# Unread TensorE products behind the sums of a Sinkhorn routing stage

## What was changed

A helper `unread(n)` issues n products of two constant matrices (a row of counting numbers and an upper triangle, both bf16, 128 x 128, the second repeated four times to 512 columns) into bank 3, which nobody reads before an expert tile starts a new sum in it. Seven are issued behind the sum of each of the first 19 rounds, 20 behind the last, 10 behind the ranks and 10 behind the tile table. The wait for the constants moves ahead of the rounds.

```diff
+UNREAD_BANK = 3
+UNREAD_ROUND, UNREAD_PICK, UNREAD_RANK, UNREAD_TABLE = 7, 20, 10, 10
...
+            def unread(n):
+                for _ in range(n):
+                    pe.matmul(PS[:, UNREAD_BANK, :].rearrange("p (a c) -> p a c", a=QT), irowb[:],
+                              upperb[:].unsqueeze(1).to_broadcast([P, QT, P]), start=True, stop=True)
+
             pe.wait_ge(s["sk_ones"], 1)
+            pe.wait_ge(s["consts_made"], 7)
             for it in range(SINK):
...
                 pe.wait_ge(s["sk_part_sum"], it + 1)
                 pe.matmul(PS[:, 0, P + E1:P + 2 * E1], onesm[:], scol[:, 5, :], start=True, stop=True).then_inc(s["sk_col_sum"], 1)
-
-            pe.wait_ge(s["consts_made"], 7)
+                unread(UNREAD_ROUND if it < SINK - 1 else UNREAD_PICK)
+
             pe.wait_ge(s["picked"], 1)
...
             last.then_inc(s["ranked"], 1)
+            unread(UNREAD_RANK)
             pe.wait_ge(s["tiles_made"], 3)
...
             last.then_inc(s["tile_table_ps"], 1)
+            unread(UNREAD_TABLE)
```

## The computation

```python
def _sinkhorn(cost, n_iters=20, epsilon=0.05):
    la = cost / epsilon
    for _ in range(n_iters):
        la = la - logsumexp(la, axis=-1, keepdims=True)   # over 8 experts
        la = la - logsumexp(la, axis=-2, keepdims=True)   # over 2048 tokens
    return jnp.exp(la)

logits = xf @ gate_W.T
pi = _sinkhorn(-logits)
_, top_idx = jax.lax.top_k(pi, 2)
y = down(silu(gate(xf)) * up(xf))            # for each expert
out = sum(y[top_idx[:, k], n] * pi[:, k:k + 1] for k in range(2))
```

## Where the time went without the edit

| | |
|---|---|
| time, median of 3 runs | 824.59 us (820.13 to 828.25) |
| span of the profiled execution | 827.3 us |
| TensorE matmul busy | 614.7 us (74%), 4155 instructions |
| VectorE busy | 566.2 us (68%) |
| chain that ended last, by engine | PE 39%, DVE 34%, ACT 8%, DMA 6%, issue 6% |

### Its profile

The page is one execution under the profiler, slowest core; times in us unless marked ns, Lnnn a source line. Parts: engine busy times, 40 slices in busy tenths (PEclk is TensorE's granted clock), DMA queues, the critical chain, the costliest instruction groups (busy, mean ns, idle before and its releaser), DMA issues.

```text
span 827.3 us, 14329 instructions
## 1 busy us (share of the span) xinstructions
PE 614.7 (74%) x4155; PEld 410.4 (50%) x4155; DVE 566.2 (68%) x1563; ACT 446.1 (54%) x966; POOL 412.2 (50%) x438
## 2 busy tenths in 40 slices
PE   3598888778789777998987787778722215999991
PEld 1244344334334377988984343445221114888880
DVE  2768979879898786778856586968266665444443
ACT  2296887786778659767752444345310012555542
POOL 3416537376858562554545677854300004666741
PEclk9999999889989879999998999999855555999996
DMA  6488998556769584555746101000120000111216
GB/s 170 156 298 281 297 320 295 211 176 217 234 211 303 158 237 129 163 191 161 190 113 245 32 23 39 23 1 13 24 104 2 0 0 26 46 45 46 51 31 163
DMA packets 98613, 112.22 MB, mean 136 GB/s; under 512 B 12197, under 2 KB 81642, under 8 KB 98154
## 3 DMA queue, kind: packets, MB, share of 16 engines
q1 hardware_dynamic: 71850, 86.25, 32.3%
q0 software_dynamic: 7168, 15.61, 6.4%
q10 hardware_dynamic: 19520, 9.44, 4.0%
HBM read 84.19 MB, written 24.44 MB: 131 GB/s over the span
## 4 chain that ended last, share of the span: by engine, by line
PE 39%; DVE 34%; ACT 8%; DMA 6%; issue 6%; SPq 3%; POOL 2%; DVEq 1%; ACTq 0%; POOLq 0%
PE PS L2350 4%; PE PS L2163 4%; DMA oh<-index 4%; DVE NMp L1576 4%; PE PS L2326 3%; PE PS L2331 3%; PE PS L2176 3%; DVE oh L1477 2%; PE PS L2341 2%; PE PS L2235 2%; PE PS L2233 2%; PE PS L2278 1%; PE PS L2147 1%; DVE pk L1512 1%; DVE xn L1160 1%
## 5 line engine op out<-in xcount | busy, mean ns | idle before, releaser
L704 POOL DMA_INDIRECT yb<-ys,yrow x64 | 62.8, 981 | 56.4 <-PE PS L2163 21.7
L652 POOL DMA_INDIRECT xs<-xn,row x64 | 70.7, 1105 | 38.5 <-DVE row L1338 20.6
L795 POOL DMA_INDIRECT xg<-xrows,tok x39 | 37.5, 961 | 103.8 <-issue 103.5
L2046 PE MATMUL PS<-oh,T 128*128 128x512 bf16 x240 | 69.9, 402 | 15.6 <-ACT oh L943 15.2
L1477 DVE TENSOR_SCALAR oh<-oh,pcol 128x2048 bf16<-128x2048 bf16 x80 | 65.3, 816 | 18.8 <-DMA oh<-index 17.4
L2051 PE MATMUL PS<-oh,T 128*32 128x512 bf16 x960 | 70.9, 404 | 0.0
L2163 PE MATMUL PS<-xT,wgu 128*96 128x128 f32 x512 | 70.6, 284 | 0.0
L942 ACT ACTIVATE oh<-oh,pcol 128x512 bf16<-128x512 bf16 x80 | 57.7, 721 | 14.8 <-DMA oh<-index 14.8
L2163 PEld LDWEIGHTS PS<-xT,wgu 128*96 128x96 f32 x512 | 63.5, 172 | 0.0
L2060 PE MATMUL PS<-ident,gs 128*128 128x128 f32 x320 | 54.5, 295 | 11.0 <-ACT vv L964 10.6
L943 ACT ACTIVATE oh<-oh,pcol 128x512 bf16<-128x512 bf16 x80 | 57.8, 722 | 2.6
(11 more groups left out here) (413 smaller groups left out, 1631.9 us busy)
## 6 DMA issues: line engine op xcount, KB each, us to landing
oh<-index SPq DMA_DIRECT2D x80, 512.0 KB, 4.0
oh<-index SPq DMA_DIRECT2D x80, 128.0 KB, 5.2
x<-xs SPq DMA_DIRECT2D x128, 64.0 KB
ys<-y ACTq DMA_DIRECT2D x64, 128.0 KB
w<-in_w SPq DMA_DIRECT2D x8, 384.0 KB, 5.5
xs<-nil SPq DMA_DIRECT2D x7, 320.0 KB
xs<-nil SPq DMA_DIRECT2D x32, 64.0 KB
wg1r<-in_wg SPq DMA_DIRECT2D x1, 2048.0 KB, 8.4
```

The costliest lines, as they stand in the source:

```text
L652: pool.indirect_dma_start(xs[:], bass.IndirectOffsetOnAxis(ap=row0[:, QT * b + t, k:k + 1], axis=0), xn1[:, b % 2, t, :], None).then_inc(s ...
L704: pool.indirect_dma_start(yb[:, b % 2, t, k, :], None, ys[b // 2][:], bass.IndirectOffsetOnAxis(ap=yrow0[:, QT * b + t, k:k + 1], axis=0))\
L2046: pe.matmul(o, T2[:, b % 2, p, n // NK, :], oh[:, slot, GH, :], start=(p == 0), stop=False, skip_group_check=True)
```

## On the chip

Change in run time: -0.89%.

| | before | changed |
|---|---|---|
| time, median of 17 runs each | 825.85 us (820.13 to 832.62) | 818.96 us (815.72 to 829.66) |
| ratio to the kernel before | | 0.9911 [0.9884, 0.9938] |
| span of the profiled execution | 827.3 us | 821.4 us |
| TensorE matmul busy | 614.7 us | 645.8 us |
| VectorE busy | 566.2 us | 561.2 us |

So the stretches of the traces are read beside the ratios.

The account below looks back on a forecast made before the run. It took a chain of small steps, with TensorE at half clock once a round, to bound the stretch. Gains of 5.7, 0.5 and 2.2 us make 8.4; less 1.5 to 2 leaves 6.8: 818 us, range 812 to 824.

Parts of the forecast that it names:

- That the clock would rise and what it would cost to wait for it: Rounds of the routing: two rounds until the clock rises, 2.4 us, less what returns; seven products at half clock take 3.3 us.
- The sums: Sum over partitions in each round: nineteen at 0.30 instead of 0.60 us give 5.7 us.
- The ranks: Sixteen products after the rounds, 0.94 us before: the faster clock gives about 0.5 us.
- The first expert tiles: Start of the expert tiles: 0.70 and 0.60 us on two rows, about as much again on their neighbours, 2.2 us.
- Relapses: Within the routing: perhaps one fall of the clock, as rounds taking a maximum leave longer breaks; inside the 1.5 to 2 us deduction.
- what is taken off them: Deduction from the 8.4 us of gains, for the wait until the clock rises and perhaps one relapse: 1.5 to 2 us.
- The strongest way to the other side: Rounds: clock falls again or never stays up, nearly every round waits 1.2 us; about 840 us; slower by over 1%: 0.06.
- the queue of 20 outlasting the picking: Before the ranks: 20 unread products, 9.3 us at half clock, outlast the 5.6 us of picking.

## Afterwards

### Why the prediction was right, and which of its terms were not

The main cause is TensorE's clock. In the kernel before, the granted clock is 0.50 (1.2 GHz) through the whole routing; with seven unread products of 512 columns behind each sum it is 1.00 (2.4 GHz) from the third round on. The small product that every round waits for takes 0.39 instead of 0.60 us, and the 20 rounds take 50.99 instead of 54.50 us from first to last sum. The same number of unread products in the same places, but of 32 columns, left the clock at 0.50, the sum at 0.60 us and the rounds at 54.49 us: it is the clock and not a filled queue. Nor is it the shorter idle time before a sum: in the changed kernel a sum that followed unread products without a break, at clock 0.50, took 0.60 us, and one that came after a break of 2.03 us, at clock 1.00, took 0.39 us. The mean granted clock of whole launches says the same beyond the single traces: 0.915 to 0.941 in the 17 of the changed kernel, 0.867 to 0.897 in the 29 of the kernel before that were timed with the experiments, and 0.872 to 0.890 in the 12 with 32 columns.

The prediction gave 818 us, and 818.96 us was measured, 0.9911 [0.9884, 0.9938] of the time before. The traces put 5.63 us into the routing (87.41 to 81.78 us, first sum to fourth expert tile). The interval allows 5.1 to 9.6 us (0.0062 and 0.0116 of 825.85), so the routing can be the whole of it; whether anything outside it changed isn't shown. Term by term:

- **That the clock would rise and what it would cost to wait for it.** It was right that the clock rises. It was said that two rounds pass until it does, each held back 1.2 us because seven products at half clock (put at 3.3 us) outlast the break. Seven took 3.15 us, but the first lot falls into round 1, which takes a maximum and has a break of 3.02 us after a sum of 0.60 us, and during the second lot the clock rose, so that it took 2.34 us. The first three sums start 3.63 and 2.63 us apart, against 3.62 and 2.56 us before. The ramp cost under 0.1 us; the sum had taken off 1.6 us for it and for a relapse together.
- **The sums.** Halving all 0.60 us was the mistake: the pair of products takes 0.39 us at the doubled clock, so a sum gives 0.21 us and not 0.30. Seventeen at the full clock give 3.5 us, from the first to the last, where 5.7 had been put. A term that was read off streaming products (0.70 us for three of 512 columns at the full clock, 1.42 at half) was applied to one of 8 columns. That few columns gain little is seen in the products of the ranks, in bf16, before and after (line, shape, busy time and mean ns of one):

```profile
L2287 PE MATMUL PS<-pickb,onesb 128*128 128x128 bf16 x1 | 0.3, 314 | 0.0
L2287 PE MATMUL PS<-pickb,onesb 128*128 128x8 bf16 x1 | 0.2, 168 | 0.0
...
L2295 PE MATMUL PS<-pickb,onesb 128*128 128x128 bf16 x1 | 0.2, 219 | 0.0
L2295 PE MATMUL PS<-pickb,onesb 128*128 128x8 bf16 x1 | 0.2, 166 | 0.0
```

  The Trainium skill, "TensorE: Matmul & The Clock Gate", section Single matmul latency, puts the fixed part of an isolated bf16 product at about the same wall time at either clock. The bf16 product of 8 columns agrees (168 and 166 ns); the pair of float32 products with their two weight loads (0.50 us before, 0.30 us after) took a third less, so for it the rule doesn't hold.
- **The ranks.** Predicted 0.5 us. From the ranks to the table it took 7.47 instead of 7.89 us, 0.4 us. This hangs on the 20 products behind the last sum: without them it took 7.91 us. Another 0.3 us, for which the prediction had no term, lies between the last sum and the ranks (5.73 instead of 6.04 us), where the last sum too runs at the full clock. What the ten products behind the ranks give was not run apart; the clock fell before the table in spite of them.
- **The first expert tiles.** Predicted 2.2 us (0.7 and 0.6 us on two rows "and about as much again", which would make 2.6), measured 1.4 us (18.98 to 17.59 us from the table to the fourth tile). With the lot behind the table alone it was 1.9 us. Most of the difference lies between the second and the third tile (2.34 us against 1.93): in the changed kernel's trace the turn of the fourth tile, which TensorE does just ahead of the third tile's products, waits for gathered tokens that by the profile came 3.90 us after the gather was issued, where the median gather took 2.5 us. With the table's lot alone, at the full clock too, there was no such wait. Why this gather was late isn't shown:

```profile
690.87 3.90 DMA xg<-xrows,tok
...
694.80 0.14 PEld L2313 LDWEIGHTS PS<-ident,xg 128*128 128x128 f32 x1 [0.32 <-DMA xg<-xrows,tok]
```

- **Relapses.** One was allowed for. In the changed kernel's trace the clock falls once within the routing, between ranks and table, and that costs little: the table's products wait for VectorE's masks. In the kernel with 28 instead of 10 products behind the ranks, one execution in all, it also fell under the 20 products of the picking, which took 6.16 instead of 4.48 us, and in the first expert tile; together these two cost 1.6 us. The rounds ahead were the same, so the place of a fall isn't set by the program alone. The Trainium skill, "TensorE: Matmul & The Clock Gate", section Part 1: The HAM clock gate, says that the chip's monitor runs free of the kernel and that the point at which the clock rises shifts from run to run. For the rise the traces agree: the second lot of seven, under which it came, took 2.34 us in the changed kernel, 1.94 with the rounds' lots alone and 1.76 with the 28 products. That a fall shifts too is what the two traces show; that it also does so between launches of the changed kernel is likely but wasn't observed.

So the errors went against each other: the gains were put 3.1 us too high (2.2 on the sums, 0.8 on the tiles, 0.1 on the ranks), against 0.3 us that was left out, and what is taken off them about 1.5 us too high. Together they gave 6.8 us, where the traces show 5.6 in the routing and the medians differ by 6.9. The mechanism was right; that the forecast came within 1 us of the median is luck. The gains can be had apart. With the rounds' lots alone the routing was 3.63 us shorter and the kernel took 821.09 us (0.994 [0.9905, 0.9975]); with the table's lot alone it was 1.93 us shorter (0.9965 [0.9918, 1.0012]). That the two make 5.56 of the 5.63 us of the full change is in part chance: the full change also gains 0.4 us on the ranks and loses 0.5 on the tiles, mostly by the late gather. The strongest way to the other side, a clock that keeps falling so that the lots stand in the way of the sums, did not come about in the rounds of any of the three traces that have lots of seven products of 512 columns. A piece of it, the queue of 20 outlasting the picking, came in the one with the 28 products and cost 0.5 us.

### What to carry to other kernels

Where TensorE gives one small product per round to a chain on another engine, look at the granted clock of that stretch: at 1.2 GHz the product costs more, and unread products behind it can raise the clock. Here seven of 512 columns did and seven of 32 did not; nothing between was run. They fit the break at the full clock with room to spare (1.67 us, which leaves TensorE idle for another 0.51 us in each round of 2.43); what happens without that room was not run. Price the gain by how much the small product itself changes (0.60 to 0.39 us here), not by half of it, and count what comes right after the quiet stretch: ten products in a wait of 4.4 us gave the first expert tiles 1.4 and 1.9 us in two traces, and 0.3 us in a third, where the clock fell again. For gains of half a per cent compare stretches between two fixed instructions; the spans scattered by more than that through work far ahead of the change.

### What the runs showed of the hardware

- Seven products of 32 columns per round, with TensorE busy 11.51 of 40 us, left the granted clock at 0.50; seven of 512 columns, 30.11 of 40 us, held it at 1.00 in the kernel with the rounds' lots alone, through breaks of up to 2.03 us.
- The clock can fall while TensorE is fully busy: it stood at 0.50 from 671 to 672 us in the kernel with 28 products behind the ranks, where TensorE had been at work without a break since 669.14 us, after a break of 2.03 us. What counts is not the present activity alone. It can also hold through such a break and the work behind it: in the changed kernel it stayed at 1.00 from 664 to 676 us, over the same break of 2.03 us.
- A float32 pair of products of 8 columns took 0.60 us at half and 0.39 us at the full clock; a bf16 product of 8 columns 168 and 166 ns, one of 128 columns 314 and 219 ns.
- Ten unread products took 4.47 us at half and 2.32 us at the full clock: in the wait of 4.4 us for the gathered tokens even the slow ones cost next to nothing.
